# Row sums by four 32-column blocks of TensorE in one PSUM bank, in an attention layer on one core

## The chip, the cores and the metric

The kernel runs on one core of a Trainium2 chip. The metric is the device time of one execution in microseconds (us). Three runs of the kernel before took 4184.6, 4185.65 and 4186.35 us; their median, 4185.65 us, is the time before.

## What is computed

The input x is 8 images of 32 x 32 tokens with 768 channels. A group norm, an attention over all 1024 tokens of an image with 12 heads of 64 channels and a decomposed relative position term, an output projection, and the residual:

```
qkv = x @ qkv_w.T + qkv_b                      # x after the group norm
rel_h_attn = jnp.einsum('bnhwc,hkc->bnhwk', q5, rel_h)
rel_w_attn = jnp.einsum('bnhwc,wkc->bnhwk', q5, rel_w)
scores = jnp.einsum('bnqd,bnkd->bnqk', q, k) * scale + bias
attn = jax.nn.softmax(scores, axis=-1)
out = jnp.einsum('bnqk,bnkd->bnqd', attn, v)
...
return out @ proj_w.T + proj_b
```

The change is in the softmax's denominator: for each head the sum of exp(score) over 1024 keys, one number for each of the 1024 queries.

## The kernel before

Three parts follow each other, with a barrier between them. `project_qkv` makes q, k and v and stores them. `attend` does the attention. `project_out` does the last projection and adds the residual. Only `attend` is touched.

`attend` works through 48 pairs of heads (`NIT = 48`: 8 images by 6 pairs). In one pair n there are two heads, e = 0 and 1. Keys lie on the partitions in 8 blocks of 128 (kb = 0 to 7), queries along the free dimension (T = 1024, two halves of HALF = 512). For each kb, TensorE (the engine PE):

- computes scores for both heads (`scores`, L867: three products of two matmuls each, in a rounded 32-bit type, full 128 columns wide),
- interleaves matmuls of the next pair that serve its row maxima (`max_tile`, L843, into the PSUM tensor `aux`),
- multiplies the probabilities of the block of keys before by v (`values`, L878: four float32 matmuls, head 0 in columns 0 to 63 of the array and head 1 in columns 64 to 127, into `ps_o`).

ScalarE (ACT) takes exp of the scores into `prob` (L696). GpSimd (POOL) adds the 8 blocks of `prob` up element by element into `prob_sum`, per head (L631 the first addition of a pair, L634 the others); this is so before and after. What is left is a sum over the 128 partitions. `denominators` (L882 to L894) does it on PE: a matmul with a matrix of ones, four of them per pair, into `aux`. Head 0 uses columns 0 to 63 of the array and fills partitions 0 to 63 with 64 equal copies of its sums; head 1 does the same in columns and partitions 64 to 127. Two halves of queries go to the two banks of `aux` (a bank holds 512 float32 per partition). These matmuls are plain float32, and so are `prob_sum` and `ones`.

Behind it, ACT copies `aux` to `den` (`copy_denominators`, L678), SyncE (SP, which issues the DMAs) stores two rows of it, reads them back as 128 x 16, DVE inverts them (L762), and they come back over all partitions as `rec` (`reshape_denominators`). DVE multiplies the output by it (`normalise`), one pair later. For the last pair there is no such detour: DVE takes the reciprocal of `aux` itself (L804).

The order on each engine is written out by hand, with semaphores. `denominators(n - 1)` stands in step kb = 1 of pair n, behind `values(n, s, 0)`. It waits for `offs_out` (ACT has copied the position terms of pair n + 2 out of `aux`, L651 and L653), for `max_t_done`, and for the sums of POOL. Those who wait for it (`den_done`) are ACT at L678 and POOL at L630, which may not overwrite `prob_sum` before. The first `max_tile` behind it, in step kb = 2, waits for `den_out`, the copy of L678.

Of the kernel before, what the change touches and what calls it, by code (L numbers as in the profile page):

```python
# [25 lines left out]
F32 = mybir.dt.float32  # L26
F32R = mybir.dt.float32r
ACT = mybir.ActivationFunctionType
# [3 lines left out]
P = 128  # L32
B, HS, WS, C = 8, 32, 32, 768
T = HS * WS
HALF = T // 2
NH, D = 12, 64
NPAIR = NH // 2
NIT = B * NPAIR
# [19 lines left out]
def project_qkv(nc, x_t, w_t, bias_cols, group_mean, qk_hi, qk_lo, v_rows):  # L58
# [3 lines left out]
    VN = C // 2  # L62
    VG = 2 * (HALF // P)
    NG = QK + VG
    BANKS, SLOTS = 5, 4
    with ExitStack() as ctx:  # L66
# [3 lines left out]
        w_lo = sb("w_lo", [P, CB, 3 * C], F32R)  # L70
        x_hi = sb("x_hi", [P, 2, CB, HALF], F32R)
        x_lo = sb("x_lo", [P, 2, CB, HALF], F32R)
        x_raw = sb("x_raw", [P, CB, T], F32)

        out_slots = sb("out_slots", [P, SLOTS * (2 * HALF + VN)], F32)
        out_hi, out_lo = (out_slots[:, i * SLOTS * HALF:(i + 1) * SLOTS * HALF].rearrange("p (s t) -> p s t", s=SLOTS) for i in range(2))
        out_v = out_slots[:, 2 * SLOTS * HALF:].rearrange("p (s t) -> p s t", s=SLOTS)

# [295 lines left out]
def attend(nc, qk_hi, qk_lo, v_pairs, rel_tables, one_hots, identity, rel_scratch, den_scratch, rec_scratch, o_pairs,  # L374
# [6 lines left out]
    with ExitStack() as ctx:  # L381
        sb = lambda name, shape, dt: ctx.enter_context(nc.sbuf_tensor(name, shape, dt))
# [15 lines left out]
        prob = sb("prob", [P, 2, SLOTS, T], F32)  # L398
        prob_sum = sb("prob_sum", [P, 2, T], F32)
        raw = sb("raw", [P, T], F32)  # L400
        den = sb("den", [P, T], F32)
        den_cols = sb("den_cols", [P, 2 * T // P], F32)
        rec_cols = sb("rec_cols", [P, 2 * T // P], F32)
        rec = sb("rec", [P, T], F32)
# [1 line left out]
        ones = sb("ones", [P, D], F32)  # L406
# [6 lines left out]
        aux = pb("aux", [P, T])  # L413

        own = [slice(0, D), slice(D, P)]
# [10 lines left out]
        den_stored, den_in, rec_stored, rec_in = (sem(n) for n in ("den_stored", "den_in", "rec_stored", "rec_in"))  # L426
# [16 lines left out]
        den_done, den_out, rec_small, raw_out, o_done = (  # L443
            sem(n) for n in ("den_done", "den_out", "rec_small", "raw_out", "o_done"))
# [38 lines left out]
        def _(sp):  # L483
# [48 lines left out]
            def reshape_denominators(n):  # L532


                sp.wait_ge(den_out, n + 1)
                sp.dma_start(den_scratch, den[0:P:D, :]).then_inc(den_stored, 16)
                sp.wait_ge(den_stored, 16 * (n + 1))
                sp.dma_start(den_cols[:, :], den_scratch.rearrange("e (p j) -> (e p) j", j=2 * T // P)).then_inc(den_in, 16)
                sp.wait_ge(rec_small, n + 1)
                sp.dma_start(rec_scratch.rearrange("e (p j) -> (e p) j", j=2 * T // P), rec_cols[:, :]).then_inc(rec_stored, 16)  # L540
                if positive(n):
                    sp.wait_ge(o_done, n)
                sp.wait_ge(rec_stored, 16 * (n + 1))
                for e in range(2):
                    src = bass.AP(rec_scratch.tensor, e * T, [[0, D], [1, T]])
                    sp.dma_start(rec[own[e], :], src).then_inc(rec_in, 16)
# [91 lines left out]
        @block.scalar  # L638
        def _(act):
            act.wait_ge(tables_in, 16 * 4)  # L640
            nc.scalar.activation(table_hi[:, :], offs[:, 0, 0:P], ACT.Identity).then_inc(table_hi_done, 1)
            act.wait_ge(tables_done, 1)

            def copy_offs(n, chunks=range(4)):
                for c in chunks:
                    e, half = c // 2, c % 2
                    act.wait_ge(offs_done, 4 * n + c + 1)
                    if half == 0 and positive(n):
                        act.wait_ge(offs_stored, 32 * n)
                    cols = slice(half * HALF, (half + 1) * HALF)  # L650
                    nc.scalar.activation(offs[own[0], e, cols], aux[own[0], cols], ACT.Identity).then_inc(offs_out, 1)  # L651

                    nc.scalar.activation(offs[own[1], e, :].rearrange("p (w h) -> p h w", h=HS)[:, half * HS // 2:(half + 1) * HS // 2, :],  # L653
                                         aux[own[1], cols].rearrange("p (h w) -> p h w", w=WS), ACT.Identity).then_inc(offs_out, 1)

            def rel_high(n, s):

                act.wait_ge(rel_in, 64 * (n + 1))
                for axis in range(2):
                    raw_rows, high, _ = rel_rows(n, s, 1, axis)  # L660
                    nc.scalar.activation(high, raw_rows, ACT.Identity).then_inc(rel_hi_done[1], 1)  # L661

            def copy_q(n, s):
                act.wait_ge(hi_in, 16 * 4 * (n + 1))
                for e in range(2):
                    nc.scalar.activation(q_max[s][own[e], e, :], words(q_hi[s][own[e], e, :]), ACT.Identity).then_inc(q_copied, 1)

            def copy_output(n):
                act.wait_ge(pv_done, KB * (n + 1))
                if positive(n):  # L670
                    act.wait_ge(o_done, n)
                nc.scalar.activation(raw[:, :], ps_o[:, :], ACT.Identity).then_inc(raw_out, 1)

            def copy_denominators(n):
                act.wait_ge(den_done, n + 1)
                if positive(n):
                    act.wait_ge(den_stored, 16 * n)
                nc.scalar.activation(den[:, :], aux[:, :], ACT.Identity).then_inc(den_out, 1)  # L678

            copy_offs(0)  # L680
            act.wait_ge(consts_in, 16 * 3)
            for s in range(2):
                for e in range(2):
                    nc.scalar.activation(k_hi[s][own[1 - e], e, :], raw[own[1 - e], :], ACT.Identity).then_inc(one_hots_out, 1)
            copy_offs(1)
            rel_high(0, 0)
            copy_q(0, 0)

            def exp(n, kb, e):
                act.wait_ge(s_done, SCORES * n + 2 * kb + e + 1)  # L690

                if positive(KB * n + kb - SLOTS + 1):
                    act.wait_ge(pv_done, KB * n + kb - SLOTS + 1)
                    summed = max(kb - SLOTS, 1) if kb >= SLOTS else kb - SLOTS + 1
                    act.wait_ge(sums[e], (KB - 1) * n + summed)
                nc.scalar.activation(prob[:, e, kb % SLOTS, :], ps_s[:, e, :], ACT.Exp).then_inc(exp_done, 1)  # L696

            def pair(n, s):
                for kb in range(KB):
                    for e in range(2):  # L700
                        if kb == 0 and before(n, NIT - 2):
                            copy_offs(n + 2, (e,))
                        exp(n, kb, e)
                    if kb == 0 and positive(n):
                        copy_output(n - 1)
                    if kb == 0 and before(n, NIT - 2):
                        copy_offs(n + 2, (2, 3))
                    if kb == 1 and positive(n):
                        copy_denominators(n - 1)
                    if kb == 2 and before(n, NIT - 1):  # L710
                        rel_high(n + 1, 1 - s)
                    if kb == 3 and before(n, NIT - 1):
                        copy_q(n + 1, 1 - s)
                    if kb == 5 and isinstance(n, int):
                        k = wp_part[n]
                        act.wait_ge(wp_in, 16 * (k + 1))
                        nc.scalar.activation(wp_hi[:, k, :], wp_raw[:, :], ACT.Identity).then_inc(wp_hi_done, 1)
            pairs(act, pair)
            copy_output(NIT - 1)
# [91 lines left out]
        def _(pe):  # L811
# [70 lines left out]
            def denominators(n):  # L882

                if before(n, NIT - 3):
                    pe.wait_ge(offs_out, 8 * (n + 4))
                if before(n, NIT - 1):
                    pe.wait_ge(max_t_done, n + 2)
                for e in range(2):
                    pe.wait_ge(sums[e], (KB - 1) * (n + 1))
                for half in range(2):  # L890
                    for e in range(2):
                        cols = slice(half * HALF, (half + 1) * HALF)
                        mm = nc.tensor.matmul(aux[own[e], cols], ones[:, :], prob_sum[:, e, cols], start=True, stop=True)  # L893
                mm.then_inc(den_done, 1)  # L894

            pe.wait_ge(tables_done, 1)
# [6 lines left out]
            for u in range(2 * KB):  # L903

                e, qb = u // KB, u % KB
# [4 lines left out]
                for half in range(2):  # L910
                    cols = slice(half * HALF, (half + 1) * HALF)
                    mm = nc.tensor.matmul(ps_s[:, u % 2, cols], q_hi[0][:, e, qb * P:(qb + 1) * P], k_hi[0][:, e, cols],
                                          start=True, stop=True)
# [234 lines left out]
```

## Time and profile before

| what | value |
|---|---|
| median of 3 runs | 4185.65 us |
| the profiled execution, its own time | 4185.69 us |
| its span, first to last instruction | 4183.6 us |
| PE busy | 4031.9 us, 96% of the span |
| DVE, ACT, POOL busy | 1918.8, 1761.9, 1878.7 us |
| mean granted TensorE clock | 0.989 of full speed |
| the loop of `attend` | one pair of heads each 51.7 us |

The profiled execution's time is the device time, 2.1 us longer than the span. "Busy" is time in which an engine had an instruction in work; ends of matmuls are modelled. A pair's length is the distance between two starts of `denominators`, 2331.54 and 2383.24 us.

### The profile page before, as it was taken

Reading aid. Unit: us, or ns where it says so; the run is one execution under the profiler, and the core shown is the slowest. Engines: PE = TensorE matmul, PEld = TensorE weight load, DVE = VectorE, ACT = ScalarE, POOL = GpSimd, SP = SyncE. Lnnn points to the kernel's source line nnn. Section 1 sums busy time; section 2 is a strip of 40 time slices with the busy share of each in tenths; the row PEclk is TensorE's granted clock in tenths of the full one; section 3 lists DMA queues with packets and bytes.
Section 4 is the critical chain, followed back from the end, with each engine's and each line's share of the span. In section 5 each row is a group of like instructions: output and inputs, shape, how many; then the busy total and the mean of one; then the engine's idle time right before and its main releaser. Section 6 shows DMA issues by size and latency. Waiting matters only on the chain. (4 is left out here: it accounts for less than half of the span.)

```text
span 4183.6 us, 54140 instructions
## 1 busy us (share of the span) xinstructions
PE 4031.9 (96%) x17552; PEld 2782.6 (67%) x17552; DVE 1918.8 (46%) x2504; ACT 1761.9 (42%) x1908; POOL 1878.7 (45%) x782
## 2 busy tenths in 40 slices
PE   6999999999978999999999999999999999998999
PEld 5889898888965555555555555555555555546887
DVE  5222213222116655555555555555555555643332
ACT  3212112121125555555555555555555555541111
POOL 1000000000005777777777777777777777770000
PEclk9999999999988999999999999999999999998999
DMA  5333423423245544444444444454455444425554
GB/s 199 133 117 122 147 102 136 143 100 140 100 129 130 124 122 121 121 121 121 121 121 121 121 121 124 124 126 124 124 124 123 123 123 121 115 59 184 198 191 155
DMA packets 446019, 540.51 MB, mean 129 GB/s; under 512 B 237871, under 2 KB 288047, under 8 KB 444813
## 3 DMA queue, kind: packets, MB, share of 16 engines
q1 hardware_dynamic: 445964, 539.79, 45.1%
q8 instruction: 34, 0.56, 0.1%
q14 instruction: 21, 0.16, 0.0%
HBM read 312.02 MB, written 227.26 MB: 129 GB/s over the span
## 5 line engine op out<-in xcount | busy, mean ns | idle before, releaser
L746 DVE TENSOR_REDUCE half_max<-aux 128x1 f32<-128x512 f32 x1504 | 1011.5, 688 | 924.2 <-PE aux L843 904.3
L634 POOL TENSOR_TENSOR prob_sum<-prob_sum,prob 128x1024 f32<-128x1024 f32 x576 | 1380.6, 2430 | 20.8 <-POOL q_lo L476 18.4
L696 ACT ACTIVATE prob<-ps_s 128x1024 f32<-128x1024 f32 x768 | 782.4, 1026 | 827.8 <-PE ps_s L867 793.9
L878 PE MATMUL ps_o<-prob,v 128*64 128x512 f32 x3072 | 743.6, 605 | 0.0
L843 PE MATMUL aux<-k_hi,q_hi 128*128 128x512 f32 x1504 | 579.1, 410 | 3.9 <-DVE half_max L746 3.9
L609 POOL MEMSET offs<- 128x128 f32 x1 | 0.2, 205 | 1197.7 <-POOLq L66 1197.7
L867 PE MATMUL ps_s<-q_hi,k_hi 128*128 128x512 f32 x1536 | 500.6, 407 | 17.7 <-ACT prob L696 17.7
L631 POOL TENSOR_TENSOR prob_sum<-prob 128x1024 f32<-128x1024 f32 x96 | 227.4, 2389 | 593.7 <-PE aux L893 563.7
L867 PE MATMUL ps_s<-q_max,k_lo 128*128 128x512 f32 x1536 | 481.4, 395 | 0.0
L867 PE MATMUL ps_s<-q_lo,k_hi 128*128 128x512 f32 x1536 | 478.3, 392 | 0.0
L346 PE MATMUL ps_qkv<-x_hi,w_hi 128*128 128x512 f32 x1152 | 450.1, 391 | 9.2 <-issue 9.2
L346 PE MATMUL ps_qkv<-x_lo,w_hi 128*128 128x512 f32 x1152 | 449.3, 390 | 0.0
L346 PE MATMUL ps_qkv<-x_hi,w_lo 128*128 128x512 f32 x1152 | 449.3, 390 | 0.0
L843 PEld LDWEIGHTS aux<-k_hi,q_hi 128*128 128x128 f32 x1504 | 263.6, 187 | 250.8 <-issue 190.7
L878 PEld LDWEIGHTS ps_o<-prob,v 128*64 128x64 f32 x3072 | 186.3, 136 | 354.2 <-issue 351.7
L867 PEld LDWEIGHTS ps_s<-q_hi,k_hi 128*128 128x128 f32 x1536 | 276.4, 190 | 145.7 <-ACT prob L696 94.6
L205 ACT ACTIVATE out_slots<-ps_qkv,bias 128x512 fp32r<-128x512 f32 x192 | 132.1, 688 | 569.4 <-PE ps_qkv L346 569.3
L304 DVE SCALAR_TENSOR_TENSOR out_slots<-ps_qkv,bias,out_slots 128x512 fp32r<-128x512 f32 x192 | 143.0, 748 | 493.2 <-ACT out_slots L205 493.2
L867 PEld LDWEIGHTS ps_s<-q_max,k_lo 128*128 128x128 f32 x1536 | 284.7, 188 | 96.1 <-issue 36.5
L867 PEld LDWEIGHTS ps_s<-q_lo,k_hi 128*128 128x128 f32 x1536 | 288.8, 188 | 67.4
L476 POOL TENSOR_TENSOR q_lo<-rel,q_hi 32x1024 fp32r<-32x1024 f32 x96 | 254.3, 2649 | 49.3 <-ACT q_hi L661 28.6
L356 PE MATMUL ps_qkv<-w_hi,x_hi 128*128 128x384 f32 x768 | 257.4, 335 | 1.0 <-DVE w_lo L241 1.0
(82 smaller groups left out, 4677.2 us busy)
## 6 DMA issues: line engine op xcount, KB each, us to landing
rel_d<-offs SPq DMA_DIRECT2D x96, 512.0 KB, 2.9
q_hi_d<-out_slots SPq DMA_DIRECT2D x96, 256.0 KB, 2.1
q_lo_d<-out_slots SPq DMA_DIRECT2D x96, 256.0 KB, 2.3
k_hi_d<-out_slots SPq DMA_DIRECT2D x96, 256.0 KB, 2.1
k_lo_d<-out_slots SPq DMA_DIRECT2D x96, 256.0 KB, 2.3
v_d<-out_slots SPq DMA_DIRECT2D x128, 192.0 KB, 2.1
qp<-q_hi_d SPq DMA_DIRECT2D x48, 512.0 KB, 6.3
qp<-q_lo_d SPq DMA_DIRECT2D x48, 512.0 KB, 7.9
```

The costliest lines, as they stand in the source:

```text
L205: nc.scalar.activation(out_hi[:, s, :].bitcast(F32R), ps[:, g % BANKS, :], ACT.Identity, bias=bias[:, g:g + 1]).then_inc(hi_out, 1)
L304: nc.vector.scalar_tensor_tensor(out_lo[:, s, :].bitcast(F32R), ps[:, g % BANKS, :], bias[:, g:g + 1], out_hi[:, s, :], ALU.add, ALU.subtr ...
L346: last_mm = nc.tensor.matmul(out, w[:, k, cols], x[:, h, k, :], start=(k == 0 and j == 0), stop=(k == CB - 1 and j == 2))
L356: last_mm = nc.tensor.matmul(out, x[:, h, k, toks], w[:, k, cols], start=(k == 0 and j == 0), stop=(k == CB - 1 and j == 2))
L476: engine.tensor_tensor(low, raw_rows, words(high), ALU.subtract).then_inc(rel_lo_done[e], 1)
L631: nc.gpsimd.tensor_tensor(prob_sum[:, e, :], prob[:, e, 0, :], prob[:, e, 1, :], ALU.add).then_inc(sums[e], 1)
L634: nc.gpsimd.tensor_tensor(prob_sum[:, e, :], prob_sum[:, e, :], prob[:, e, kb % SLOTS, :], ALU.add).then_inc(sums[e], 1)
L696: nc.scalar.activation(prob[:, e, kb % SLOTS, :], ps_s[:, e, :], ACT.Exp).then_inc(exp_done, 1)
L746: nc.vector.reduce_max(half_max[:, t:t + 1], aux[:, (t % 2) * HALF:(t % 2 + 1) * HALF], AX_X).then_inc(max_done, 1)
L843: mm = nc.tensor.matmul(aux[:, half * HALF:(half + 1) * HALF], q_hi[s][:, e, qb * P:(qb + 1) * P], k_hi[s][:, e, half * HALF:(half + 1) * ...
L867: mm = nc.tensor.matmul(ps_s[:, e, cols], k[s][:, e, keys], q[s][:, e, cols], start=(j == 0), stop=(j == 2))
L878: mm = nc.tensor.matmul(ps_o[own[e], cols], v[s][:, kb, own[e]], prob[:, e, kb % SLOTS, cols], start=(kb == 0), stop=(kb == KB - 1))
```

## The change

In all pairs but the last, the four matmuls with ones take 32 columns of ones instead of 64, each lies in its own block of 32 columns of the array (g = 0 to 3), and all four write the same bank of `aux`: partitions 0 to 31 hold head 0's first half of queries, 32 to 63 its second half, 64 to 95 and 96 to 127 those of head 1. The copy to `den` is 512 wide instead of 1024, and the store takes four rows of 512 instead of two of 1024. The last pair keeps the old form, since DVE there reads `aux` over all 64 partitions of each head. POOL keeps all running sums, as before. Everything else stands where it stood.

```diff
+QUAD = P // 4
...
-        den = sb("den", [P, T], F32)
+        den = sb("den", [P, HALF], F32)
...
                 sp.wait_ge(den_out, n + 1)
-                sp.dma_start(den_scratch, den[0:P:D, :]).then_inc(den_stored, 16)
+                sp.dma_start(den_scratch.rearrange("e (h t) -> (e h) t", h=2), den[0:P:QUAD, :]).then_inc(den_stored, 16)
...
-                nc.scalar.activation(den[:, :], aux[:, :], ACT.Identity).then_inc(den_out, 1)
+                nc.scalar.activation(den[:, :], aux[:, 0:HALF], ACT.Identity).then_inc(den_out, 1)
...
-                for half in range(2):
-                    for e in range(2):
-                        cols = slice(half * HALF, (half + 1) * HALF)
-                        mm = nc.tensor.matmul(aux[own[e], cols], ones[:, :], prob_sum[:, e, cols], start=True, stop=True)
+                if isinstance(n, int) and n == NIT - 1:
+
+                    for half in range(2):
+                        for e in range(2):
+                            cols = slice(half * HALF, (half + 1) * HALF)
+                            mm = nc.tensor.matmul(aux[own[e], cols], ones[:, :], prob_sum[:, e, cols], start=True, stop=True)
+                else:
+                    for g in range(4):
+                        cols = slice(g % 2 * HALF, (g % 2 + 1) * HALF)
+                        mm = nc.tensor.matmul(aux[g * QUAD:(g + 1) * QUAD, 0:HALF], ones[:, 0:QUAD], prob_sum[:, g // 2, cols],
+                                              start=True, stop=True)
                 mm.then_inc(den_done, 1)
```

On PE, in step kb = 1 of a pair, the instructions stand so before:

```order
L867 MATMUL ps_s<-q_max,k_lo 128x512 x2
L878 MATMUL ps_o<-prob,v 64x512 [waits exp_done,raw_out]
L878 MATMUL ps_o<-prob,v 64x512 x3
L893 MATMUL aux<-prob_sum,ones 64x512 [waits sum0,sum1,max_t_done,offs_out]
L893 MATMUL aux<-prob_sum,ones 64x512 x3
L867 MATMUL ps_s<-q_hi,k_hi 128x512 [waits exp_done]
```

and so in the changed kernel (whose L868, L879 and L900 are L867, L878 and L893 of before):

```order
L868 MATMUL ps_s<-q_max,k_lo 128x512 x2
L879 MATMUL ps_o<-prob,v 64x512 [waits exp_done,raw_out]
L879 MATMUL ps_o<-prob,v 64x512 x3
L900 MATMUL aux<-prob_sum,ones 32x512 [waits sum0,sum1,max_t_done,offs_out]
L900 MATMUL aux<-prob_sum,ones 32x512 x3
L868 MATMUL ps_s<-q_hi,k_hi 128x512 [waits exp_done]
```

Nothing has moved; four matmuls of 64 partitions of output became four of 32, with the same waits and neighbours. On ACT, behind the exps of step kb = 1, before and now:

```order
L696 ACTIVATE prob<-ps_s 128x1024 [waits sum1,pv_done,s_done]
L678 ACTIVATE den<-aux 128x1024 [waits den_done]
L696 ACTIVATE prob<-ps_s 128x1024 [waits sum0,pv_done,s_done]
```

```order
L697 ACTIVATE prob<-ps_s 128x1024 [waits sum1,pv_done,s_done]
L679 ACTIVATE den<-aux 128x512 [waits den_done]
L697 ACTIVATE prob<-ps_s 128x1024 [waits sum0,pv_done,s_done]
```

The copy stands at the same place and is half as wide.

## Rows read from the trace of the kernel before

**Rows 1.** The page's part 1: busy time, share of the span, instructions.

```profile
PE 4031.9 (96%) x17552; PEld 2782.6 (67%) x17552; DVE 1918.8 (46%) x2504; ACT 1761.9 (42%) x1908; POOL 1878.7 (45%) x782
```

**Rows 2.** Stretches of the span: each engine's busy us, granted clock, DMA.

```profile
0.00:1137.00 1137.00, 1104.77 (x5361) 976.32 (x5362) 300.64 (x385) 240.97 (x336) 11.04 (x7) 1.00 0.37 132
1500.00:3500.00 2000.00, 1957.21 (x8095) 1126.61 (x8095) 1172.50 (x1548) 1161.22 (x1163) 1501.64 (x621) 1.00 0.49 123
3765.00:4183.00 418.00, 394.85 (x1728) 326.35 (x1728) 138.10 (x194) 60.67 (x96) 0.00 (x0) 0.97 0.51 182
```

**Rows 3.** PE's waits from 1500 to 3500 us: total, times, longest.

```profile
PE aux L893 <- ACT offs L653: 30.4, 39, 0.8
PE ps_s L867 <- ACT prob L696: 12.4, 39, 0.3
```

**Rows 4.** Groups by line and shape: busy us, mean ns, idle before.

```profile
L878 PE MATMUL ps_o<-prob,v 128*64 128x512 f32 x3072 | 743.6, 605 | 0.0
L867 PE MATMUL ps_s<-q_lo,k_hi 128*128 128x512 f32 x1536 | 478.3, 392 | 0.0
L893 PE MATMUL aux<-prob_sum,ones 128*64 128x512 f32 x384 | 94.6, 611 | 38.4 <-ACT offs L653 34.5 <-POOL prob_sum L634 4.0
L893 PEld LDWEIGHTS aux<-prob_sum,ones 128*64 128x64 f32 x384 | 27.5, 138 | 104.4 <-issue 100.0 <-ACT offs L653 4.4
```

**Rows 5.** Line L893: ns min/median/max, first and last start.

```profile
L893 PE MATMUL aux<-prob_sum,ones x384: 592/592/1116, 1348.0 to 3761.0; 128*64 128x512 f32 x192
```

**Rows 6.** PE in order of time: start, us, line; one pair earlier, then step kb = 1.

```profile
2331.54 1.94 PE L893 MATMUL aux<-prob_sum,ones 128*64 128x512 f32 x8 [0.77 <-ACT offs L653]
...
2378.95 0.73 PE L867 MATMUL ps_s<-q_hi,k_hi 128*128 128x512 f32 x2 [0.32 <-ACT prob L696]
...
2380.52 1.94 PE L878 MATMUL ps_o<-prob,v 128*64 128x512 f32 x8
2383.24 1.94 PE L893 MATMUL aux<-prob_sum,ones 128*64 128x512 f32 x8 [0.78 <-ACT offs L653]
2385.11 0.73 PE L867 MATMUL ps_s<-q_hi,k_hi 128*128 128x512 f32 x2
2385.68 0.62 PE L867 MATMUL ps_s<-q_lo,k_hi 128*128 128x512 f32 x2
2386.14 0.62 PE L867 MATMUL ps_s<-q_max,k_lo 128*128 128x512 f32 x2
2386.60 0.62 PE L867 MATMUL ps_s<-q_hi,k_hi 128*128 128x512 f32 x2
2387.06 0.39 PE L843 MATMUL aux<-k_hi,q_hi 128*128 128x512 f32 x1
```

**Rows 7.** What PE has in work in four short windows inside that block.

```profile
2383.24 0.65 PE L893 MATMUL aux<-prob_sum,ones 128*64 128x512 f32 x2 [0.78 <-ACT offs L653]
...
2383.70 0.63 PE L893 MATMUL aux<-prob_sum,ones 128*64 128x512 f32 x2
...
2384.12 0.63 PE L893 MATMUL aux<-prob_sum,ones 128*64 128x512 f32 x2
...
2384.55 0.63 PE L893 MATMUL aux<-prob_sum,ones 128*64 128x512 f32 x2
```

**Rows 8.** The weight loads (PEld) of the same block.

```profile
2383.21 0.23 PEld L893 LDWEIGHTS aux<-prob_sum,ones 128*64 128x64 f32 x4 [1.64 <-issue]
2383.70 0.17 PEld L893 LDWEIGHTS aux<-prob_sum,ones 128*64 128x64 f32 x2 [0.26 <-issue]
2384.13 0.17 PEld L893 LDWEIGHTS aux<-prob_sum,ones 128*64 128x64 f32 x2 [0.26 <-issue]
```

**Rows 9.** ACT in order of time around the block.

```profile
2381.36 0.59 ACT L651 ACTIVATE offs<-aux 64x512 f32<-64x512 f32 x1
2381.97 1.03 ACT L653 ACTIVATE offs<-aux 64x512 f32<-64x512 f32 x1
2383.03 1.94 ACT L696 ACTIVATE prob<-ps_s 128x1024 f32<-128x1024 f32 x2
2385.30 1.03 ACT L678 ACTIVATE den<-aux 128x1024 f32<-128x1024 f32 x1 [0.33 <-PE aux L893]
2386.95 1.03 ACT L696 ACTIVATE prob<-ps_s 128x1024 f32<-128x1024 f32 x1 [0.63 <-PE ps_s L867]
```

**Rows 10.** ACT's copy of 128 x 512 elsewhere in the kernel.

```profile
L205 ACT ACTIVATE out_slots<-ps_qkv,bias 128x512 fp32r<-128x512 f32 x192 | 132.1, 688 | 569.4 <-PE ps_qkv L346 569.3
```

**Rows 11.** POOL's first addition of a pair.

```profile
2385.33 4.73 POOL L631 TENSOR_TENSOR prob_sum<-prob 128x1024 f32<-128x1024 f32 x2 [12.49 <-PE aux L893]
```

## The prediction, made before the changed kernel ran

> **What bounds the kernel now.** I read the page's busy shares first. PE is busy 96% of the span, and no other engine gets past half [rows 1]. The table of stretches then shows where that holds: in the long loop of `attend`, from 1500 to 3500 us, PE is busy 1957 of 2000 us at the full granted clock, and DVE, ACT and POOL have 1172, 1161 and 1502 us of work [rows 2]. The waits say what ends PE's few idle moments there: 39 times some 0.78 us in front of `denominators`, until ACT has copied the position terms out of `aux`, and 39 times 0.32 us in front of a score, until ACT has done an exp [rows 3]. These are 1.1 us in a pair of 51.7 us. So what PE spends on an instruction in the loop is paid in full, and what it no longer spends is gained in full, unless a wait takes its place.
>
> **The block that is changed.** PE starts `denominators` at 2383.24 us and the next score at 2385.11 us: 1.87 us for four matmuls of the code [rows 6]. It is the same in all pairs, to judge by the minimum and the median of the line, both 592 ns [rows 5]. The four instructions leave eight matmul records and eight weight loads, two of each per instruction [rows 4, 6]. Each streams 512 columns. The rounded type of the scores does it in 0.23 us, two of them from 2385.68 to 2386.14 us [rows 6].
>
> How the eight stand side by side is what matters. Four short windows, laid where nothing of the neighbours reaches in, hold two matmuls each, and these pairs start at 2383.24, 2383.70, 2384.12 and 2384.55 us [rows 7]. So the block is four steps of 0.43 us, two matmuls in work at a time. The scores, all in one full-width array, follow each other 0.23 us apart, so two matmuls that start together cannot be in the same columns: they are one of head 0 and one of head 1. With 0.43 us per record, eight in a row would be 3.44 us; the two column blocks halve that. The rest of the 1.87 us is 0.15 us: the first loads and the change back to the full array.
>
> **What the change does to it, step by step.**
>
> Four column blocks instead of two, each with its own two records. If all four run side by side, the block is two steps of 0.43 us instead of four. That removes 2 x 0.43 = 0.86 us.
>
> What it adds: eight weight loads stand ahead of the first step instead of four. The first four take 0.23 us together at 0.14 us each, so their starts lie within 0.09 us, 0.03 us apart [rows 4, 8]. The last block of columns thus begins up to 4 x 0.03 = 0.12 us later than the last of the two does now. If loads of 32 columns take less, it is nearly nothing. I take the middle, 0.06 us. No row shows a load of 32 columns; the nearest is this one of 64.
>
> So a block saves 0.86 - 0.06 = 0.80 us, between 0.74 and 0.86.
>
> A change of the array's division, from 64 to 32 columns, now lies between `values` and `denominators`. TensorE's rows show what such a change costs at most at the other end: a part of the 0.15 us above. But it lies under a wait: `values` starts at 2380.52 and takes the same 1.87 us, to 2382.39, and `denominators` can't start before ACT has finished L653 at 2383.00 [rows 6, 9]. I cost it at nothing; without that cover it would be at most 0.15 x 47 = 7 us. The Trainium skill, TensorEngine Tiling (Array Packing), section Key Properties, says that a change of tiling mode drains the engine; the 0.8 us of idle time here would hold that drain as well.
>
> Do new waits appear behind it? The next score needs the exp of head 0, the first of the two of 1.94 us from 2383.03 us on, done at 2384.03; it would start at 2385.11 - 0.80 = 2384.31 us, 0.3 us behind [rows 9]. The score of head 1 needs the second exp, done at 2384.97, and would start at 2386.60 - 0.80 = 2385.80 us. The first row-maximum matmul, at 2387.06 - 0.80 = 2386.26 us, needs the copy of L678 [rows 6]. The block's result is there some 0.8 us earlier, while ACT still has its exps until 2384.97. The copy of 128 x 512 takes 0.69 us by the nearest row, after 1.03 us before [rows 9, 10], so it ends about 2385.7 us, 0.5 us ahead. Had it stayed 1024 wide it would still end by 2386.0. The narrower copy is thus worth nothing by itself. ACT's next exp waits for PE as before.
>
> POOL may start its sums 0.8 us earlier; it waited 12.49 us for `denominators` there and will wait some 11.7 us, as the pair is shorter by the same amount [rows 11]. The DMA of four rows of 2 KB instead of two of 4 KB moves the same bytes and nobody on PE's path waits for it within the pair.
>
> **The sum.** 47 blocks (the last pair keeps its form) x 0.80 us = 37.6 us. The profiled execution's own time is 4185.69 us, 0.04 us over the median of the three runs, so 4185.7 - 37.6 = 4148.1 us. With 0.86 us it is 4145.3, with 0.74 us 4150.9.
>
> **The rivals.**
>
> *In order, no gain* (chance 0.17). A matmul's second record must wait for its first, since both are in the same columns. If PE took records strictly in the order of the code, the pattern for the old form would be first | second and next first | ..., five steps, and the new form would have five as well. The steps now are four and not five [rows 7], which speaks against it, but with two column blocks the engine only had to look two records ahead. If it keeps at most four records or two streams going, four blocks take four steps again and the time stays 4185.7 us, within 2 us. The Trainium skill, TensorE: Matmul & The Clock Gate, section The mechanism, says that matmuls start and end strictly in program order; by that rule the change would give nothing. The four pairs of rows 7 do not fit it, since order alone would make five steps.
>
> *One step saved* (0.08). Two streams and then a partial overlap: three steps, 47 x 0.43 = 20.2 us less, 4165.5 us.
>
> *Slower* (0.10). Blocks of 32 columns don't run side by side, because four streams from SBUF at once are more than the two of now: each record of 0.43 us would stand alone, eight steps instead of four, 4 x 0.43 x 47 = 80.8 us more, 4266.5 us. For it speaks only that no row shows more than two streams; against it that two already run without any loss, two records in 0.43 us. It decides as soon as the block takes over 1.87 + 8.4 / 47 = 2.05 us instead of 1.87.
>
> *The full gain* has the remaining 0.65, nearest to the rows: side by side is what the two blocks do now.
>
> **How the numbers follow.** About 0.2% (8.4 us) is what a measurement of this kernel can tell from no change. Faster: 0.65 + 0.08 = 0.73. Same: 0.17. Slower: 0.10. The likeliest case alone would lie in 4145 to 4152 us. To leave out no more than 2 in 10 the range has to take in no gain: 4144 to 4188 us, without the slower case and a small rest.
>
> **What would show it.** Right: the eight records of the new line start in two groups, 0.43 us apart, with four in work at a time; from the block's start to the next score about 1.07 us; a pair 50.9 us long; PE's busy time in `denominators` down from 94.6 us to some 55; POOL's wait about 11.7 us. The waits of 0.78 and 0.32 us per pair stay. Wrong: four pairs as now (no gain), or eight single starts (slower); or a new wait of PE for `prob` or `den` behind the block, which would mean that the exps or the copy were nearer than the 0.3 us I leave.

## The result, and the profile after

The changed kernel took 4143.36 us (median of 4 runs, 4141.44 to 4143.7), beside 4185.94 us for the kernel before in the same comparison. The ratio is 0.9897, with a 95% interval of 0.9884 to 0.991: 42.6 us faster. The forecast was 4148.1 us, its likeliest case 4145 to 4152 us and its range 4144 to 4188 us. The time lies 0.6 us below the range.

PE around one block in the changed kernel, in order of time (start, duration, engine and line), as [rows 6] of before:

```profile
2363.28 1.94 PE L879 MATMUL ps_o<-prob,v 128*64 128x512 f32 x8
2366.01 1.06 PE L900 MATMUL aux<-prob_sum,ones 128*32 128x512 f32 x8 [0.79 <-ACT offs L654]
2367.00 0.73 PE L868 MATMUL ps_s<-q_hi,k_hi 128*128 128x512 f32 x2
...
2368.96 0.39 PE L844 MATMUL aux<-k_hi,q_hi 128*128 128x512 f32 x1
```

From the block's start to the next score it is 0.99 us, after 1.87. The row-maximum matmul (L844) comes 2.95 us behind the block's start, after 3.82. Nothing new stands between; the wait of 0.79 us in front is the one of before. The two short windows that answer to [rows 7] now hold four matmuls each, and there are two of them instead of four:

```profile
2366.01 0.64 PE L900 MATMUL aux<-prob_sum,ones 128*32 128x512 f32 x4 [0.79 <-ACT offs L654]
...
2366.44 0.64 PE L900 MATMUL aux<-prob_sum,ones 128*32 128x512 f32 x4
```

The weight loads of the block, as [rows 8]:

```profile
2365.98 0.19 PEld L900 LDWEIGHTS aux<-prob_sum,ones 128*32 128x32 f32 x8 [1.64 <-issue]
```

All eight loads are done in 0.19 us, less than the 0.23 us that the first four took before. The groups of line and shape (busy us, mean ns, idle before), as [rows 4] and the copy of [rows 9]:

```profile
L900 PE MATMUL aux<-prob_sum,ones 128*32 128x512 f32 x376 | 50.1, 601 | 34.8 <-ACT offs L654 34.8
L679 ACT ACTIVATE den<-aux 128x512 f32<-128x512 f32 x47 | 28.5, 606 | 3.7 <-PE aux L900 3.7
L900 PEld LDWEIGHTS aux<-prob_sum,ones 128*32 128x32 f32 x376 | 8.6, 107 | 74.8 <-issue 70.4 <-ACT offs L654 4.4
```

376 records are 47 blocks of eight; with the last pair's old form (2.7 us) PE has 52.8 us in `denominators`, after 94.6. The waits of PE and of POOL in the loop, 1500 to 3500 us, as [rows 3] and [rows 11]:

```profile
PE aux L900 <- ACT offs L654: 31.4, 40, 0.8
PE ps_s L868 <- ACT prob L697: 12.3, 39, 0.3
```

```profile
POOL prob_sum L632 <- PE aux L900: 454.5, 40, 11.7
```

PE's two waits per pair are unchanged and none has joined them. POOL waits up to 11.7 us instead of 12.49, as a pair is 50.8 us instead of 51.6 (medians over the pairs of each trace; the 51.7 us ahead of the prediction are one pair).

### The profile page after: what moved, and what is told of

Read it like the earlier page. It is cut to its first block and busy times, and to the rows that moved or that the text cites. A ratio compares the mean times of both kernels' runs of the same rounds, so it can differ in the third digit from the quotient of the medians.

```text
span 4141.4 us, 54140 instructions
## 1 busy us (share of the span) xinstructions
PE 3990.3 (96%) x17552; PEld 2763.9 (67%) x17552; DVE 1928.8 (47%) x2504; ACT 1735.4 (42%) x1908; POOL 1869.3 (45%) x782
## 5 line engine op out<-in xcount | busy, mean ns | idle before, releaser
L879 PE MATMUL ps_o<-prob,v 128*64 128x512 f32 x3072 | 743.6, 605 | 0.0
L844 PE MATMUL aux<-k_hi,q_hi 128*128 128x512 f32 x1504 | 579.1, 411 | 2.4 <-DVE half_max L747 2.4
L868 PE MATMUL ps_s<-q_hi,k_hi 128*128 128x512 f32 x1536 | 501.1, 407 | 19.5 <-ACT prob L697 19.5
L868 PE MATMUL ps_s<-q_max,k_lo 128*128 128x512 f32 x1536 | 482.3, 395 | 0.0
L868 PE MATMUL ps_s<-q_lo,k_hi 128*128 128x512 f32 x1536 | 478.4, 392 | 0.0
L844 PEld LDWEIGHTS aux<-k_hi,q_hi 128*128 128x128 f32 x1504 | 263.6, 187 | 249.0 <-issue 190.7
L879 PEld LDWEIGHTS ps_o<-prob,v 128*64 128x64 f32 x3072 | 186.3, 136 | 353.7 <-issue 351.2
L868 PEld LDWEIGHTS ps_s<-q_hi,k_hi 128*128 128x128 f32 x1536 | 276.4, 190 | 149.8 <-ACT prob L697 98.3
L868 PEld LDWEIGHTS ps_s<-q_max,k_lo 128*128 128x128 f32 x1536 | 285.0, 188 | 96.6 <-issue 36.5
L868 PEld LDWEIGHTS ps_s<-q_lo,k_hi 128*128 128x128 f32 x1536 | 288.8, 188 | 67.7
```

Of the source, the lines that this page charges most:

```text
L844: mm = nc.tensor.matmul(aux[:, half * HALF:(half + 1) * HALF], q_hi[s][:, e, qb * P:(qb + 1) * P], k_hi[s][:, e, half * HALF:(half + 1) * ...
L868: mm = nc.tensor.matmul(ps_s[:, e, cols], k[s][:, e, keys], q[s][:, e, cols], start=(j == 0), stop=(j == 2))
L879: mm = nc.tensor.matmul(ps_o[own[e], cols], v[s][:, kb, own[e]], prob[:, e, kb % SLOTS, cols], start=(kb == 0), stop=(kb == KB - 1))
```

## The experiments

**The copy of 1024 columns put back.**

```diff
-        den = sb("den", [P, HALF], F32)
+        den = sb("den", [P, T], F32)
-                sp.dma_start(den_scratch.rearrange("e (h t) -> (e h) t", h=2), den[0:P:QUAD, :])
+                sp.dma_start(den_scratch.rearrange("e (h t) -> (e h) t", h=2), den[0:P:QUAD, 0:HALF])
-                nc.scalar.activation(den[:, :], aux[:, 0:HALF], ACT.Identity).then_inc(den_out, 1)
+                nc.scalar.activation(den[:, :], aux[:, :], ACT.Identity).then_inc(den_out, 1)
```

> The changed kernel, but ACT copies 1024 columns again (both banks) and the store takes the first 512 of its four rows. If the whole gain comes from the four column blocks on PE (my theory), the time is that of the changed kernel, 4143.4 us within 1 us: the copy would end about 0.4 us later than now (2367.62 + 1.03 = 2368.65 us) and the first row-maximum matmul comes at 2368.96 us. If the narrow copy carries a part of the gain (rival), such as what I did not foresee of it, some 2 to 5 us of it are lost: 4146 to 4148 us.

Measured: 4150.68 us (4148.51 to 4151.63, 5 runs), ratio to before 0.9914, interval 0.9901 to 0.9928. My expectation was wrong, and so was the prediction where it called the narrow copy worth nothing. The block is as short as in the changed kernel, but behind it, first PE, then ACT, in order of time:

```profile
2368.39 1.06 PE L900 MATMUL aux<-prob_sum,ones 128*32 128x512 f32 x8 [0.78 <-ACT offs L654]
2369.39 0.73 PE L868 MATMUL ps_s<-q_hi,k_hi 128*128 128x512 f32 x2
...
2371.37 0.49 PE L844 MATMUL aux<-k_hi,q_hi 128*128 128x512 f32 x1
2371.70 0.63 PE L868 MATMUL ps_s<-q_lo,k_hi 128*128 128x512 f32 x2
```

```profile
2368.18 1.94 ACT L697 ACTIVATE prob<-ps_s 128x1024 f32<-128x1024 f32 x2
2370.01 1.03 ACT L679 ACTIVATE den<-aux 128x1024 f32<-128x1024 f32 x1
2371.23 1.03 ACT L697 ACTIVATE prob<-ps_s 128x1024 f32<-128x1024 f32 x1 [0.19 <-PE ps_s L868]
```

The copy ends at 2371.04 us and the row-maximum matmul that waits for it starts at 2371.37, 0.33 us later. Without the wait it would be 2.95 us behind the block's start, 2371.34. It is hardly late itself, but the next score follows it by 0.33 us instead of 0.22 (2368.96 to 2369.18 us in the changed kernel): here even a wait of 0.03 us delays the matmul behind it by another 0.1 us. Together this is 0.14 us per pair, and 47 x 0.14 = 6.6 us is most of the 7.3 us between the two medians. The intervals of the two ratios overlap a little, but the slowest run of the changed kernel (4143.7 us) is faster than the fastest of this one (4148.51 us). The table of waits shows none of it, since the matmul in front was still counted as in work.

**Narrower, but not more side by side.** The kernel before with 32 columns of ones in each of its two blocks, in all pairs but the last:

```diff
-                        mm = nc.tensor.matmul(aux[own[e], cols], ones[:, :], prob_sum[:, e, cols], start=True, stop=True)
+                        mm = nc.tensor.matmul(aux[e * D:e * D + P // 4, cols], ones[:, 0:P // 4], prob_sum[:, e, cols],
+                                              start=True, stop=True)
```

> The kernel before, with 32 columns of ones instead of 64, but still only two column blocks (0 to 31 and 64 to 95), two banks and the wide copy. If it is the number of blocks side by side that counts (my theory), a block of the row sums still takes four steps: 1.85 us instead of 1.87, and the time is 4185 us within 2. If narrower matmuls or their shorter weight loads (0.107 us against 0.137) carry a good part of the gain (rival), it is 10 us or more below before.

Measured: 4185.58 us (11 runs), ratio 0.9999, interval 0.999 to 1.0008. No change that the times can tell. The line's rows, matmuls and weight loads (busy us, mean ns), then one block and its first loads in order of time:

```profile
L899 PE MATMUL aux<-prob_sum,ones 128*32 128x512 f32 x376 | 89.8, 595 | 34.7 <-ACT offs L653 34.7
...
L899 PEld LDWEIGHTS aux<-prob_sum,ones 128*32 128x32 f32 x376 | 21.1, 108 | 102.0 <-issue 97.5 <-ACT offs L653 4.4
```

```profile
2384.59 1.91 PE L899 MATMUL aux<-prob_sum,ones 128*32 128x512 f32 x8 [0.78 <-ACT offs L653]
2386.43 0.73 PE L867 MATMUL ps_s<-q_hi,k_hi 128*128 128x512 f32 x2
```

```profile
2384.56 0.17 PEld L899 LDWEIGHTS aux<-prob_sum,ones 128*32 128x32 f32 x4 [1.63 <-issue]
```

89.8 / 47 = 1.91 us of busy time per block, against 50.1 / 47 = 1.07 with four blocks of the same width. To the next score it is 1.84 us, after 1.87: of the 0.87 us that a block saves, the width alone gives 0.03 and the number of blocks 0.84. The loads take 0.108 us instead of 0.138, and the first four are done in 0.17 us instead of 0.23. The changed kernel also writes one bank instead of two, which no run takes apart from the number of blocks; but its rows have four records in work at once, one in each block.

**Another order of the four matmuls.** The kernel before, both halves of head 0 first:

```diff
-                for half in range(2):
-                    for e in range(2):
+                for e in range(2):
+                    for half in range(2):
```

> The kernel before with the four matmuls in another order: both halves of head 0, then both of head 1, so that four records for the same 64 columns stand ahead of the first for the others. If the engine looks ahead of them as far as it likes, a block still takes four steps of 0.43 us, 1.87 us, and the time is 4186 us. If it takes matmuls in the order of the code and only runs ahead where the next one finds a free weight buffer in its own block, the second block starts when head 0's third record has gone off, two steps later: six steps, 2.73 us, 47 x 0.86 = 40 us more, 4226 us.

Measured: 4184.67 us (10 runs), ratio 0.9999, interval 0.9989 to 1.0008. PE in three short windows of one block:

```profile
2382.65 0.66 PE L893 MATMUL aux<-prob_sum,ones 128*64 128x512 f32 x2 [0.78 <-ACT offs L653]
...
2383.10 0.64 PE L893 MATMUL aux<-prob_sum,ones 128*64 128x512 f32 x2
...
2383.53 0.63 PE L893 MATMUL aux<-prob_sum,ones 128*64 128x512 f32 x2
```

Still pairs, 0.43 to 0.45 us apart, though four records for the same 64 columns now stand ahead of the first for the others. The rows don't name the head of a record. But records of one column block start 0.43 us apart, as the next experiment shows, so the two that start together belong to different heads: head 1 starts at once, ahead of head 0's other records. PE doesn't take matmuls of different column blocks in the order of the code.

**All in one block of columns.** The kernel before with both heads in columns 0 to 63; head 1 overwrites head 0, so the row sums that are used are those of head 1 for both (the last pair is left as it was):

```diff
-                        mm = nc.tensor.matmul(aux[own[e], cols], ones[:, :], prob_sum[:, e, cols], start=True, stop=True)
+                        mm = nc.tensor.matmul(aux[own[0], cols], ones[:, :], prob_sum[:, e, cols], start=True, stop=True)
-                sp.dma_start(den_scratch, den[0:P:D, :]).then_inc(den_stored, 16)
+                sp.dma_start(den_scratch, den[0:2, :]).then_inc(den_stored, 16)
```

> The kernel before with all four matmuls in columns 0 to 63, so that nothing can run side by side (head 1 overwrites head 0; the output is not the reference's). If a record costs 0.43 us of stream and side by side is the whole gain, a block takes eight steps, 3.58 us, 47 x 1.72 = 81 us more than before, 4266 us. If the pairs of records that start together were the two of one instruction (rival), the block stays at 1.87 us and the time at 4186 us.

Measured: 4261.4 us (4 runs), ratio 1.018, interval 1.0164 to 1.0195. PE in three short windows and from the block to the next score:

```profile
2417.09 0.59 PE L899 MATMUL aux<-prob_sum,ones 128*64 128x512 f32 x1
...
2417.52 0.59 PE L899 MATMUL aux<-prob_sum,ones 128*64 128x512 f32 x1
...
2417.95 0.59 PE L899 MATMUL aux<-prob_sum,ones 128*64 128x512 f32 x1
```

```profile
2416.64 3.62 PE L899 MATMUL aux<-prob_sum,ones 128*64 128x512 f32 x8 [0.78 <-ACT offs L653]
2420.18 0.73 PE L867 MATMUL ps_s<-q_hi,k_hi 128*128 128x512 f32 x2
```

Single starts, 0.43 us apart, eight of them, 3.54 us. One record costs 0.43 us of its block's columns, and what starts together in the other kernels are records of different blocks. 47 x (3.54 - 1.87) = 78 us; the time is 76 us longer. Four, two and one column blocks give 0.99, 1.87 and 3.54 us.

**The same kernel twice more.** No edit; the question was a difference in the last pair of heads.

> The changed kernel once more, unedited, to see whether the last pair of heads falls out differently from run to run. There TensorE waits for GpSimd's 14 additions, and these took 4.7 + 28.15 us in some kernels and 4.7 + 29.8 us in others, depending on whether VectorE's two long operations get in between. If that is settled by chance in each run, 28.15 or 29.8 us may come out here; if the program fixes it, it is 28.15 us again, with VectorE's L796 at 14.5 us.

> The kernel before once more, unedited, for the same question. If the program fixes it, GpSimd's last twelve additions take 29.8 us again, one of them about 3.4 us, and VectorE's L795 2.8 us; by chance it may be 28.15 and 14.5 us.

Measured: 4143.22 and 4185.76 us (one run each). In the changed kernel's first profile, POOL and DVE in the last pair, in order of time:

```profile
3689.09 28.15 POOL L635 TENSOR_TENSOR prob_sum<-prob_sum,prob 128x1024 f32<-128x1024 f32 x12
```

```profile
3703.57 14.48 DVE L796 TENSOR_TENSOR wp_lo<-wp_raw,wp_hi 128x768 fp32r<-128x768 f32 x1 [15.13 <-ACT wp_hi L718]
3717.98 1.21 DVE L771 TENSOR_TENSOR o<-raw,rec 128x1024 f32<-128x1024 f32 x1
```

and in its second:

```profile
3686.04 29.78 POOL L635 TENSOR_TENSOR prob_sum<-prob_sum,prob 128x1024 f32<-128x1024 f32 x12
```

```profile
3700.51 2.82 DVE L796 TENSOR_TENSOR wp_lo<-wp_raw,wp_hi 128x768 fp32r<-128x768 f32 x1 [15.15 <-ACT wp_hi L718]
3703.26 3.39 DVE L771 TENSOR_TENSOR o<-raw,rec 128x1024 f32<-128x1024 f32 x1
```

So it differs from run to run of one kernel: either DVE's subtraction takes 14 us, until POOL's last addition is done, or it gets in between two additions and POOL loses 1.6 us. In the last pair PE waits for POOL. The kernel before came out the second way both times. Yet the two runs of the changed kernel are 0.3 us apart, so other differences made it up in this one.

**Beyond the change: start the block earlier.** The new form writes only one bank, so it need not wait for the fourth copy of position terms, which reads the other bank.

```diff
                 if before(n, NIT - 3):
-                    pe.wait_ge(offs_out, 8 * (n + 4))
+                    pe.wait_ge(offs_out, 8 * (n + 4) - 2)
```

> The changed kernel; since the row sums now write one bank only, PE waits in front of them for three of the four copies of position terms (those of that bank), not for the fourth. This takes away the wait of 0.78 us per pair. My theory: ACT sets the pace there, it works without a gap from before this wait until 2367.7 us, so the wait moves behind the block, where the next score needs the exp that ends about 2366.8 us; it may start 0.15 us earlier than the 2367.00 us of now. Gain 0.15 x 45 = 7 us: 4136 us. Rival: PE alone sets the pace and the full 0.78 us is gained, 35 us: 4108 us.

Measured: 4137.17 us (4 runs), ratio to before 0.9881, interval 0.9866 to 0.9896. PE in the same stretch:

```profile
2362.36 1.94 PE L879 MATMUL ps_o<-prob,v 128*64 128x512 f32 x8
2364.23 1.06 PE L900 MATMUL aux<-prob_sum,ones 128*32 128x512 f32 x8
2365.95 0.74 PE L868 MATMUL ps_s<-q_hi,k_hi 128*128 128x512 f32 x2 [0.65 <-ACT prob L697]
```

The wait in front of the block is gone and 0.65 us stand behind it, for the exp. The interval overlaps with the changed kernel's; the pair's length, 50.66 us after 50.79, says the same 6 us.

**Start earlier, in an order of ACT that allows it,** with the copy to `den` on DVE. The edit of the wait, as above, and with it (the function `copy_denominators` itself moves to DVE too):

```diff
 # ACT, pair(n, s)
                         exp(n, kb, e)
+                    if kb == 1 and before(n, NIT - 2):
+                        copy_offs(n + 2, (3,))
...
-                        copy_offs(n + 2, (2, 3))
-                    if kb == 1 and positive(n):
-                        copy_denominators(n - 1)
+                        copy_offs(n + 2, (2,))
 # DVE, pair(n, s)
                 for kb in range(1, KB):
+                    if kb == 1 and positive(n):
+                        copy_denominators(n - 1)
```

> As the early start, and ACT does both exps of key block 1 ahead of the fourth copy of position terms, and DVE, which is idle there for 8 us, copies the row sums to den. By my theory (ACT's order is what keeps PE waiting) nothing of PE's work is late then: exps done by 2366.1 us, fourth copy by 2367.7, needed with its signal by 2368.1 at the first row-maximum matmul. The full 0.78 us x 45 = 35 us below the changed kernel: 4108 us. If something else holds PE there (rival), it stays above 4130 us.

Measured: 4107.31 us (4106.98 to 4108.42, 5 runs), ratio to before 0.9813, interval 0.9799 to 0.9826: 79 us below before and 36 below the changed kernel. PE:

```profile
2344.91 1.94 PE L881 MATMUL ps_o<-prob,v 128*64 128x512 f32 x8
2346.77 1.06 PE L902 MATMUL aux<-prob_sum,ones 128*32 128x512 f32 x8
2347.77 0.73 PE L870 MATMUL ps_s<-q_hi,k_hi 128*128 128x512 f32 x2
...
2351.44 1.94 PE L881 MATMUL ps_o<-prob,v 128*64 128x512 f32 x8
2353.30 0.73 PE L846 MATMUL aux<-k_hi,q_hi 128*128 128x512 f32 x2
```

`values`, the row sums and the next scores now follow each other without a wait. This is the version that beats both kernels.

**The same order with the copy on ACT.** As above, but `copy_denominators` stays on ACT, behind the fourth copy.

> As the one before, but the copy to den stays on ACT, behind the fourth copy of position terms. It ends about 2368.3 us and by the experiment with the wide copy the first row-maximum matmul starts 0.33 us behind its end, 2368.64 us, against 2368.96 us in the changed kernel: 0.32 us x 45 = 14 us gained, 4129 us. If that distance of 0.33 us is not a fixed price of the signal (rival), the gain is 0.6 us or more per pair: 4115 us or less.

Measured: 4133.46 us (4 runs), ratio 0.9877, interval 0.9862 to 0.9892, which overlaps with the changed kernel's. PE and ACT:

```profile
2365.61 0.49 PE L846 MATMUL aux<-k_hi,q_hi 128*128 128x512 f32 x1 [0.36 <-ACT den L679]
2365.94 0.62 PE L870 MATMUL ps_s<-q_lo,k_hi 128*128 128x512 f32 x2
```

```profile
2364.68 0.60 ACT L679 ACTIVATE den<-aux 128x512 f32<-128x512 f32 x1
```

The copy ends at 2365.28 and PE starts at 2365.61: 0.33 us again, as with the wide copy. The time is 4.5 us over the 4129 us expected. I had left out that the score behind the matmul that waited comes 0.33 us later instead of 0.22: 45 x 0.1 = 4.5 us. The other 26 us down to the version above come with the copy moved to DVE.

**The copy on DVE and nothing else.** The changed kernel with `copy_denominators` moved from ACT to DVE as above, and PE's wait and the order of the position terms left as they were.

> The changed kernel with the copy to den on DVE instead of ACT and nothing else. By my theory the narrow copy already is ready 0.4 us before it is needed, so the time does not move: 4143 us within 2. If the copy on ACT still costs something (rival), such as by the exps behind it, 5 us or more are gained: 4138 us or less.

Measured: 4145.7 us (4 runs), ratio 0.9903, interval 0.9888 to 0.9918: no gain over the changed kernel, rather 2.3 us more, and 0.7 us beyond the 2 us of room in my expectation. A pair is 50.79 us long as there. The last one came out at 35.8 us instead of 34.2, and what follows its block at 425.0 us instead of 424.0; the second run of the changed kernel has 35.85 and 425.1, so this too can come without an edit. With PE's wait in place, it is worth nothing to have ACT free earlier.

## Why the prediction was off

- **PE is the bound, and what it saves is gained.** Right. PE's busy time fell by 41.6 us, the span by 42.2.
- **Eight records, two at a time, in four steps of 0.43 us, of different column blocks.** Right. That eight would stand alone in one block was worked out as 3.44 + 0.15 us and measured 3.54.
- **Four blocks side by side, two steps less.** Right: groups of four, 0.43 us apart. The rival of a strict order in the code is refuted by the other order of heads, where PE passed four records by. The rivals of a partial overlap and of no overlap didn't occur.
- **The step that failed is the size of the block's saving,** 0.80 us with an upper end of 0.86. It is 0.87: from its start to the next score a block took 1.867 us and takes 0.996, the medians over the 47 blocks of each trace. I charged 0.06 us (0.12 at most) for four more weight loads, at the distance of the old ones. The experiment with two narrow blocks shows the term in two parts. Loads of 32 columns are shorter, four in 0.17 us instead of 0.23, and give 0.03 us back (1.84 us instead of 1.87). The four more make it eight in 0.19 us, and going from two to four column blocks then takes the block from 1.84 to 1.00 us, within 0.02 us of the 0.86 of two steps. So the term that I put at a loss of 0.06 us came out as a gain of 0.01. With 0.87, the sum would be 4185.7 - 40.9 = 4144.8 us.
- **The remaining 1.4 us** have no cause in the change that I can show. The last pair of heads was 34.2 us from block to block in the profiled run, after 36.65: 0.87 of this is the block, the rest is the way POOL and DVE fell out, which differs between runs. In the second profile of the changed kernel this pair took 35.85 us and the total was the same. The start and the end of `attend` differ between runs of one kernel by a microsecond or more too. The low end of the range, 4144 us, left no room for such scatter on top of the full gain; medians of the kernel before in three comparisons went from 4185.5 to 4186.55 us.
- **The waits behind the block.** None appeared, as said. But the margin was overrated: I took the matmul as free once ACT's copy had ended, and PE starts 0.33 us after that. So the narrow copy, which I priced at nothing, is worth 7.3 us: without it a part of the gain is given back. This second miss didn't move the forecast, as the copy was narrow in the changed kernel.
- **The mode change is hidden under the wait.** The wait stayed at 0.79 us, as predicted. Where it was taken away, the block starts 1.87 us after `values` (2362.36 to 2364.23 us). That isn't free. It is the distance at which matmuls of the full array follow `values` too (2351.44 to 2353.30 us), and four steps of 0.43 us are only 1.72. So the change from 64 to 32 columns costs as much as the one from 64 to the full array, at most 0.15 us by this estimate. What 64 after 64 columns would take without the wait, no run shows.

## What to carry to other kernels

Count what runs side by side, not how wide it is: matmuls with few output rows can be put into four blocks of columns, and the time is that of one block's share, 0.99 us against 1.87 and 3.54 here. Fewer banks written then pay a second time, since waits on the other banks can go; but a wait that is taken away only pays if what stands behind it is ready too, so look at the engine that was waited for and not only at the wait. Leave a third of a microsecond, as measured here twice behind a copy of ACT, between the end of what PE waits for and the start it should keep.

## What was not expected of the hardware

- PE runs matmuls of different column blocks out of the order of the code: with four records for one block ahead in the code, two matmuls were in work from the first 0.05 us of the row sums on, and records of one block start 0.43 us apart.
- Weight loads of 32 columns took 0.107 us, of 64 columns 0.138, of 128 some 0.19; into four blocks, eight were done in 0.19 us.
- From the end of an ACT copy to the start of the matmul that waits for it: 0.33 us in two kernels. The matmul behind one that waited came 0.33 us later, where it is 0.22 to 0.23 in the stream.
- A DVE subtraction with two inputs in SBUF that takes 1.0 to 2.8 us elsewhere took 14.48 us beside POOL's additions that follow each other without a pause. The Trainium skill, SBUF — State Buffer, section SBUF: two separate sides, says of the port pair that both share that the one that starts first holds it for the whole instruction. One addition takes 2.4 us, so the 14.48 us fit that only if POOL's next addition got the pair ahead of DVE each time; why it does so in one run and not in the other, nothing here shows.
